# Two-layer cross-attention network on eight cores: the first stage relaid by halves of the heads and pairs of batches

## The diff under test

Loads: the first half of Wk comes by itself ahead of the first half of Wq; x comes in two pairs of batches, the second behind Wv. Only the first half of Wk and of Wq is transposed at first, and both products of a half (even and odd heads, which lie in the two halves of the 128 partitions) are issued alternately (`fused_pair`, 8 products of 64 rows in two banks). Products of zeros are put between: 8 at the start (before 6), 4, 1 and 5 behind the steps of the first stage. Keys 0 to 2 then come at once, the tokens of the first pair of batches, keys 3, and the transposes of the second halves. The second pair of weight products moves into slot 0 behind the first scores; with it VectorE's low parts of them, moments and normalisation of the second pair of batches. Those tokens are transposed in slot 1, between keys 6 and 7; the first values follow keys 7, the second wait for the tokens' low part. The copy of the second half of the transposed Wk goes from VectorE to ScalarE.

```diff
 HI8 = H // 2
-KEYS_AT = (2, 0, 4, 6, 4, 6, 0, 4)
+KEYS_AT = (2, 0, 4, 2, 6, 4, 0, 4)
+WQ_BANK = ((0, 6), (0, 1))
+WK_BANK = ((2, 7), (2, 3))
 ITEMS = 2 * NB
...
-        LD = sems("ld_", "x ident wq0 ctx wo0 wo1 up dn small0 small1")
+        LD = sems("ld_", "x0 x ident wq0 wk0 ctx wo0 wo1 up dn small0 small1")
         RAW = [sems(f"raw{s}_", "loaded hi lo") for s in range(3)]
...
             sp.dma_start(ident[:], a["ident"]).then_inc(LD["ident"], 16)
-            sp.dma_start(raw[0:CD, 1], a["L0_xattn_Wk"]).then_inc(RAW[1]["loaded"], 16)
+            sp.dma_start(raw[0:CD, 1, 0:BANK], a["L0_xattn_Wk"][:, 0:BANK]).then_inc(LD["wk0"], 16)
             sp.dma_start(raw[:, 0, 0:BANK], a["L0_xattn_Wq"][:, 0:BANK]).then_inc(LD["wq0"], 16)
             sp.dma_start(ctx_raw[:], a["ctx_768"].rearrange("b k d -> k b d")).then_inc(LD["ctx"], 16)
-            sp.dma_start(by_batch(x[:], NB), a["x"].rearrange("b t d -> t b d")).then_inc(LD["x"], 16)
+            sp.dma_start(by_batch(x[:, 0:PW], PAIR), a["x"][0:PAIR].rearrange("b t d -> t b d")).then_inc(LD["x0"], 16)
             sp.dma_start(raw[:, 0, BANK:], a["L0_xattn_Wq"][:, BANK:]).then_inc(RAW[0]["loaded"], 16)
+            sp.dma_start(raw[0:CD, 1, BANK:], a["L0_xattn_Wk"][:, BANK:]).then_inc(RAW[1]["loaded"], 16)
             sp.dma_start(raw[0:CD, 2], a["L0_xattn_Wv"]).then_inc(RAW[2]["loaded"], 16)
+            sp.dma_start(by_batch(x[:, PW:], PAIR), a["x"][PAIR:].rearrange("b t d -> t b d")).then_inc(LD["x"], 16)
             sp.dma_start(bo[0][:], all_rows(a["L0_xattn_bo"], P)).then_inc(LD["wo0"], 16)
...
                 for _ in range(n):
-                    T.matmul(bank(0, P, BANK), zeros[:, 0:P], zeros[:, 0:BANK], start=True, stop=True)
+                    T.matmul(bank(6, P, BANK), zeros[:, 0:P], zeros[:, 0:BANK], start=True, stop=True)
...
                 for b in range(NB):
-                    last = T.transpose(bank(5, CD, NK, b * NK), ctx_raw[:, b], ident[0:NK, 0:NK])
+                    last = T.transpose(bank(7, CD, NK, b * NK), ctx_raw[:, b], ident[0:NK, 0:NK])
                 last.then_inc(C["ctxT_psum"], 1)
...
                         if half == 0:
-                            pe.wait_ge(LD["wq0"], 16)
+                            pe.wait_ge(LD["wk0"] if s else LD["wq0"], 16)
                         else:
                             pe.wait_ge(RAW[s]["loaded"], 16 * (L + 1))
-                    last = T.transpose(bank(2 * s + c // 4, P, rows, c % 4 * rows), raw[0:rows, s, c * P:(c + 1) * P], ident[0:rows, 0:rows])
+                    last = T.transpose(bank((WQ_BANK, WK_BANK)[s][L][c // 4], P, rows, c % 4 * rows), raw[0:rows, s, c * P:(c + 1) * P], ident[0:rows, 0:rows])
                     if c % 4 == 3:
                         last.then_inc((K["wqT_psum"], K["wkT_psum"])[s], 1)
+
+            def fused_pair(half, b):
+
+                pe.wait_ge(K["wqT_sb"], half + 1)
+                pe.wait_ge(K["wkT_sb"], half + 1)
+                for i in range(HALF):
+                    m = HALF * half + i
+                    for odd in range(2):
+                        r = slice(DH * odd, DH * (odd + 1))
+                        last = T.matmul(bank(b + odd, CD, P, i * P), wkT[r, m * CD:(m + 1) * CD], wqT[r, m * P:(m + 1) * P],
+                                        start=True, stop=True)
+                        if i == HALF - 1:
+                            last.then_inc(K["f_psum"], 1)
...
                 if j < 2:
-                    if L == 0 and j == 1:
-
-                        pe.wait_ge(K["f_lo"], 4)
                     if L == 1:
...
                 if k == 0:
-                    for p in (4, 5):
-                        pe.wait_ge(K["kp_lo"], p - 1)
-                        keys(0, p, KEYS_AT[p])
+                    pe.wait_ge(K["kp_lo"], 3)
+                    fused_pair(1, 4)
+                    keys(0, 4, KEYS_AT[4])
+                    pe.wait_ge(K["f_lo"], 4)
+                    keys(0, 5, KEYS_AT[5])
                 if k == 1:
...
                     pe.wait_ge(K["kp_lo"], 5)
+                    tokens_T(0, 1)
+                    pe.wait_ge(K["kp_lo"], 6)
                     keys(0, 7, KEYS_AT[7])
-                    pe.wait_ge(K["kp_lo"], 6)
-                    for n in range(2):
-                        values(0, n, values_bank(0, n))
+                    values(0, 0, values_bank(0, 0))
+                    pe.wait_ge(X[0]["xnT_lo"], NPAIR)
+                    values(0, 1, values_bank(0, 1))
                 if k in WT_BEHIND:
...
             pe.wait_ge(C["warm"], 1)
-            warm(6)
+            warm(8)
             pe.wait_ge(LD["ident"], 16)
-            weights_qk_T(0, 1)
+            weights_qk_T(0, 1, 0)
+            warm(4)
             weights_qk_T(0, 0, 0)
+            warm(1)
             context_T()
-            fused(0, 0, 4)
-
-            pe.wait_ge(C["ctxT_lo"], 1)
-            fused(0, 1, 5)
+            fused_pair(0, 4)
+            warm(5)
+            keys(0, 0, KEYS_AT[0])
+            keys(0, 1, KEYS_AT[1])
+            keys(0, 2, KEYS_AT[2])
+            tokens_T(0, 0)
+            pe.wait_ge(K["kp_lo"], 1)
+            keys(0, 3, KEYS_AT[3])
+            pe.wait_ge(X[0]["xnT_lo"], 1)
             weights_qk_T(0, 0, 1)
-            tokens_T(0, 0)
-
-            pe.wait_ge(K["wkT_sb"], 2)
-            keys(0, 0, KEYS_AT[0])
-            tokens_T(0, 1)
-            pe.wait_ge(K["wqT_sb"], 2)
-            keys(0, 1, KEYS_AT[1])
-            pe.wait_ge(K["f_lo"], 2)
-            keys(0, 2, KEYS_AT[2])
-            pe.wait_ge(X[0]["xnT_lo"], 2)
-            keys(0, 3, KEYS_AT[3])
-            pe.wait_ge(K["kp_lo"], 2)
-            for q in (2, 3):
-                fused(0, q, q)
+            weights_qk_T(0, 1, 1)
             for k in range(ITEMS + 2):
...
                 act.wait_ge(K["wqT_psum"], 2 * L + q + 1)
-                S_.copy(wqT[:, q * BANK:(q + 1) * BANK], bank(q, P, BANK)).then_inc(K["wqT_sb"], 1)
+                S_.copy(wqT[:, q * BANK:(q + 1) * BANK], bank(WQ_BANK[L][q], P, BANK)).then_inc(K["wqT_sb"], 1)
...
             def x0_before(k):
-                if k < 2:
-                    for p in (4 + 2 * k, 5 + 2 * k):
+                if k == 0:
+                    for p in (4, 5):
                         keys(0, p, KEYS_AT[p])
+                if k == 1:
+                    keys(0, 6, KEYS_AT[6])
+                    tokens_hi(0, 1)
+                    keys(0, 7, KEYS_AT[7])
                 if (k, True) in VALUES[0]:
...
             act.wait_ge(C["ctxT_psum"], 1)
-            S_.copy(cT_h[:], bank(5, CD, KW)).then_inc(C["ctxT_hi"], 1)
+            S_.copy(cT_h[:], bank(7, CD, KW)).then_inc(C["ctxT_hi"], 1)
             for q in range(2):
                 fused(0, q, 4 + q)
+            keys(0, 0, KEYS_AT[0])
+            tokens_hi(0, 0)
+            for p in range(1, 4):
+                keys(0, p, KEYS_AT[p])
             queries_T(0, 1)
-            tokens_hi(0, 0)
-            for p in range(4):
-                keys(0, p, KEYS_AT[p])
-                if p == 0:
-                    tokens_hi(0, 1)
+            act.wait_ge(K["wkT_psum"], 2)
+            S_.copy(wkT[:, HALF * CD:], bank(WK_BANK[0][1], P, HALF * CD)).then_inc(K["wkT_sb"], 1)
             split_raw(2, 0, 0, halves(wv_h, 0, CD))
             for q in (2, 3):
-                fused(0, q, q)
+                fused(0, q, 2 + q)
             split_raw(2, 0, 1, halves(wv_h, 1, CD))
...
                 if L == 0 and k == 1:
-                    for p in (6, 7):
-                        keys_lo(0, p, KEYS_AT[p])
+                    keys_lo(0, 6, KEYS_AT[6])
+                    tokens_lo(0, 1)
+                    keys_lo(0, 7, KEYS_AT[7])
                 if k < ITEMS:
...
-            def keys_T(L):
-                for q in range(2):
+            def keys_T(L, halves=(0, 1)):
+                for q in halves:
                     dve.wait_ge(K["wkT_psum"], 2 * L + q + 1)
-                    V.tensor_copy(wkT[:, q * 4 * CD:(q + 1) * 4 * CD], bank(2 + q, P, 4 * CD)).then_inc(K["wkT_sb"], 1)
+                    V.tensor_copy(wkT[:, q * HALF * CD:(q + 1) * HALF * CD], bank(WK_BANK[L][q], P, HALF * CD)).then_inc(K["wkT_sb"], 1)
...
                 if k == 0:
-                    for p in (4, 5):
-                        keys_lo(0, p, KEYS_AT[p])
+                    for q in (2, 3):
+                        fused_lo(0, q, 2 + q)
+                    keys_lo(0, 4, KEYS_AT[4])
+                    moments(0, 1, (LD["x"], 16))
+                    keys_lo(0, 5, KEYS_AT[5])
+                    normalise(0, 1)
                 if k in WT_BEHIND:
...
             V.memset(zeros, 0.0).then_inc(C["warm"], 1)
-            keys_T(0)
-            for pr in range(NPAIR):
-                moments(0, pr, (LD["x"], 16))
+            keys_T(0, (0,))
             dve.wait_ge(C["ctxT_hi"], 1)
-            V.tensor_tensor(cT_l[:], bank(5, CD, KW), cT_h[:].bitcast(F32), ALU.subtract).then_inc(C["ctxT_lo"], 1)
```

(17 more changed lines are left out.)

## What the kernel has to compute

```python
x = x + xattn(layernorm(x), ctx, L0_xattn)   # 16 heads of 64, 128 tokens, 77 context rows of 96
x = x + moe_relu2(layernorm(x), L0_ffn)      # 16 experts, top 4, and a shared one
x = x + xattn(layernorm(x), ctx, L1_xattn)
x = x + attention_and_moe(layernorm(x), L1_ffn)

def xattn(x, context, Wq, Wk, Wv, Wo, bo):
    q, k, v = heads(x @ Wq), heads(context @ Wk), heads(context @ Wv)
    attn = softmax(einsum('bhid,bhjd->bhij', q, k) * 64 ** -0.5)
    return merge(einsum('bhij,bhjd->bhid', attn, v)) @ Wo + bo
```

## Where the time went without the edit

| | us |
|---|---|
| median of 3 runs (lowest, highest) | 216.9 (216.41, 217.47) |
| the profiled execution's own time | 217.56 |
| its span, slowest core (all cores) | 215.7 (213.2 to 215.7) |
| busy in the span: TensorE / VectorE / ScalarE / GpSimd | 197.4 / 164.5 / 131.4 / 81.9 |
| TensorE busy from 0 to 6.6, from 6.6 to 11.7, from 11.7 to 13.5 | 2.74, 5.02, 0.04 |
| TensorE and VectorE busy from 23.2 to 30.3 | 6.71, 6.80 |

### Its profile

How to read it: one execution, slowest core, us unless ns; L and a number is a source line. 1 busy time by engine, 2 the same in 40 slices (tenths; PEclk the granted TensorE clock), 3 DMA queues, 4 the chain that set the end, 5 groups by cost and what they waited for, 6 DMA issues and landing times.

```text
span 215.7 us, 3897 instructions; the slowest of 8 cores (213.2 to 215.7 us)
## 1 busy us (share of the span) xinstructions
PE 197.4 (91%) x1380; PEld 164.9 (76%) x1380; DVE 164.5 (76%) x336; ACT 131.4 (61%) x253; POOL 81.9 (38%) x100
## 2 busy tenths in 40 slices
PE   5769999999999998999879999888998999999994
PEld 1659976789988895667757779687798989868884
DVE  0265988787784898885987956948679998999882
ACT  2125785675470689664568765644287799958750
POOL 0030723444240111660527674664204508944100
PEclk9999999999999999999999999969999999999999
DMA  5997560000033000000251330312200000000001
GB/s 92 233 237 179 177 176 6 5 0 5 0 97 100 0 0 3 0 2 0 55 131 49 97 100 0 99 41 71 86 5 0 3 0 0 0 3 2 0 0 49
DMA packets 15289, 11.33 MB, mean 53 GB/s; under 512 B 3541, under 2 KB 13327, under 8 KB 15271
## 3 DMA queue, kind: packets, MB, share of 16 engines
q1 hardware_dynamic: 15271, 11.10, 19.6%
HBM read 10.83 MB, written 0.26 MB: 51 GB/s over the span
## 4 chain that ended last, share of the span: by engine, by line
PE 63%; DVE 18%; ACT 6%; issue 5%; DMA 4%; POOL 1%; SPq 1%; ACTq 0%; DVEq 0%
PE banks L75 12%; PE banks L77 11%; PE banks L76 11%; PE banks L550 6%; PE banks L520 5%; PE banks L502 5%; DMA x<-in_x 4%; PE banks L443 3%; DVE x_mx L1441 2%; DVE f_hl L1749 2%; DVE x_prob L1448 2%; DVE x_rs L1454 1%; DVE kp_l L1500 1%; PE banks L613 1%; DVE bn L1413 1%
## 5 line engine op out<-in xcount | busy, mean ns | idle before, releaser
L1885 POOL TENSOR_TENSOR x_prob<-x_prob,x_ri 128x308 f32<-128x308 f32 x32 | 22.0, 707 | 34.2 <-DVE x_ri L1456 34.2
L1749 DVE TENSOR_TENSOR f_hl<-f_h,f_hh 128x512 fp32r<-128x512 f32 x32 | 31.2, 985 | 2.4 <-ACT f_hh L1314 1.8
L1307 ACT ACTIVATE f_h<-banks,f_cols 128x256 f32<-128x256 f32 (+1 forms) x48 | 24.4, 544 | 10.1 <-PE banks L77 9.8
L1878 POOL TENSOR_TENSOR f_w_l<-raw,f_w_h 128x512 fp32r<-128x512 f32 x16 | 21.1, 1321 | 11.9 <-ACT f_w_h L1081 11.9
L75 PE MATMUL banks<-f_hh,f_w_h 128*128 128x256 f32 (+1 forms) x58 | 20.4, 352 | 1.5 <-DVE f_hl L1749 0.8
L1115 ACT COPY x_pT<-banks 77x512 f32<-77x512 f32 x32 | 17.1, 583 | 7.2 <-PE banks L502 7.1
L75 PE MATMUL banks<-xh,f_w_h 128*128 128x256 f32 (+1 forms) x58 | 20.2, 348 | 0.8 <-ACT f_h L1182 0.4
L76 PE MATMUL banks<-f_hl,f_w_h 128*128 128x256 f32 (+1 forms) x58 | 19.3, 333 | 0.0
L76 PE MATMUL banks<-xl,f_w_h 128*128 128x256 f32 (+1 forms) x58 | 19.3, 333 | 0.0
L77 PE MATMUL banks<-f_hh,f_w_l 128*128 128x256 f32 (+1 forms) x58 | 19.2, 331 | 0.0
L502 PE MATMUL banks<-ident,x_prob 128*77 128x128 f32 x128 | 18.5, 286 | 0.7 <-POOL x_prob L1885 0.4
(11 more groups left out here) (241 smaller groups left out, 507.0 us busy)
## 6 DMA issues: line engine op xcount, KB each, us to landing
raw<-in_L_ffn_W SPq DMA_DIRECT2D x8, 512.0 KB, 4.0
wo<-in_L_xattn_Wo SPq DMA_DIRECT2D x2, 512.0 KB, 7.8
raw<-in_L_xattn_Wk SPq DMA_DIRECT2D x2, 384.0 KB, 6.2
raw<-in_L_xattn_Wv SPq DMA_DIRECT2D x2, 384.0 KB, 7.1
raw<-in_L_xattn_Wq SPq DMA_DIRECT2D x2, 256.0 KB, 7.9
f_h<-in_L_ffn_up_w SPq DMA_DIRECT2D x1, 512.0 KB, 7.9
f_h<-in_L_ffn_down_w SPq DMA_DIRECT2D x1, 512.0 KB, 5.2
raw<-in_L_xattn_Wq SPq DMA_DIRECT2D x1, 512.0 KB, 6.5
```

The lines of the kernel that those rows point to most:

```text
L1307: last = S_.activation(h1[:, s % RING1, hs], bank(s % 2, P, hs.stop - hs.start, hs.start), ACT.Relu, bias=cols[:, c:c + 1])
L1749: V.tensor_tensor(hl1[:, b], h1[:, b], hh1[:, b].bitcast(F32), ALU.subtract).then_inc(M["h_lo"], 1)
L1878: G.tensor_tensor(lo[0:rows, ws], raw[0:rows, s, piece * BANK:(piece + 1) * BANK], hi[0:rows, ws].bitcast(F32), ALU.subtract).then_inc(RAW ...
L1885: G.tensor_tensor(prob[:, j % 3, hs], prob[:, j % 3, hs], ri[:, j % 2, hs].unsqueeze(2).broadcast_to([P, HALF, NK]), ALU.mult).then_inc(X[ ...
```

## Forecast, written ahead of the run

VectorE was taken to bound from 19.35 to 30.21 us, TensorE behind 30.3. An earlier start of 5.3, less 1.7 moved work and 2.9 new gaps, leaves 0.7 us: 216.1 us, range 214.3 to 218.0.

## Timing with the edit

The kernel now needs 1.0% more time.

| | before | changed |
|---|---|---|
| median, us | 217.19 (216.41 to 217.60, 4 runs) | 219.36 (218.86 to 220.14, 4 runs) |
| ratio to before, 95% interval | | 1.0103 [1.0067, 1.0139] |
| profiled execution, its own time / span | 217.56 / 215.7 | 219.0 / 217.2 |
| mean span of the 8 cores | 214.6 | 216.1 |
| mean of the 8 cores: start of the first low part of keys | 18.51 | 12.81 |

The kernel became 1.0% slower, though its first stage starts 5.7 us earlier. The last two rows were read from each core's VectorE timeline (`kp_l` and the third `x_mx`).

What follows compares the result with a forecast made beforehand.

Steps and rivals of the forecast that it cites:

- The early start: First stage: first keys at 12 to 13 us, their first low part at 13.7 to 14.4 instead of 19.35, 5.3 earlier.
- The moved work: Into VectorE's busy stretch: one pair's moments 0.7, its normalisation 0.6, one pair's tokens' low part 0.4; 1.7 us lost.
- The new waits: New gaps in VectorE's stretch: 1.0 for tokens behind keys 2, 0.9 first scores, 1.0 keys 4; 2.9 us lost.
- The clock: First stage, TensorE: filler brings the rise forward, 308-column products cost 0.14 not 0.26 us; if late, 218.4 us.
- That the gain reaches the end: Behind 30.3 us TensorE bounds, so whatever the last low part of keys gains, 0.7 us, should reach the end.

## Looking back

### Why the prediction was wrong

The prediction said 216.1 us, slightly faster, by a sum: the stage starts 5.3 us earlier, 1.7 us of work moves into VectorE's busy stretch, 2.9 us of new waits open in it, and 0.7 us is left at the last low part of keys (the 216.9 us known then less 0.7 is 216.2; the other 0.1 has no term). Measured was 219.36 us, 1.0% slower (ratio 1.0103 [1.0067, 1.0139]). Below, the stage is the time from the first low part of keys to the third maxima of the first layer, both on VectorE.

**The main cause of the outcome: VectorE's normalisation of the second pair of batches, which the change moved late, runs beside GpSimd's work on SBUF and takes 1.98 us instead of 0.60.** A second cause is the clock of TensorE, which fell in the stage; products of zeros that kept it up were worth 1.02 us of the stage. The normalisation sits on the chain that ended last, and the tokens' transposes, keys 7, their low part and the second maxima all wait for it. With only GpSimd's list reordered, so that it computes nothing large at that moment, the same two instructions took 0.60 us and the kernel 216.79 us, 0.9989 of before: the whole loss is gone with this one edit. The order of starts and ends points to one engine being held by the other: GpSimd started 0.08 us ahead (26.58 against 26.66), and VectorE's first instruction, 0.34 us when alone, ended 0.09 us behind GpSimd's. Of the stage the normalisation took 1.37 us: 20.95 against 19.59 on cores that the clock did not hold up, 20.89 against 19.52 with the clock kept up by products of zeros. Low parts taken from PSUM were not slowed beside the same GpSimd operations: in the old kernel two took 1.28 us from 23.38 on, with GpSimd's low part running from 22.95 to 24.24, and with GpSimd's list reordered they kept 1.29 and 0.80 us.

The Trainium skill, page "SBUF — State Buffer", section "Who interferes with whom", describes such a mechanism: `tensor_scalar` can enter a mode that uses the pair of SBUF ports that VectorE shares with GpSimd, and whoever has the pair keeps the other fully out for the whole instruction, while a VectorE instruction with at most one SBUF input outside such modes does not contend. By that rule a normalisation started behind GpSimd's low part does its work only once that is through. The trace agrees with the wait: 1.30 us, ending 0.09 us behind. It agrees less with a lock for the whole instruction, as the end came sooner than a full 0.34 us after; and in the old kernel a normalisation started at 13.94, 0.06 us behind GpSimd's `rstd` of 128x2 (13.88 to 14.57), took its usual 0.34 us.

Step by step:

- **The early start: right.** Forecast were the first keys at 12 to 13 and their first low part at 13.7 to 14.4; on the slowest core they came at 12.28 and 14.11. Over the cores the first low part starts 5.7 us earlier (18.51 to 12.81). x's first half landed at 10.84 there, later than the forecast 10, without harm.
- **The moved work: right as work, wrong as a price.** 1.7 us was counted with 0.6 for the normalisation, a price read where GpSimd stood idle. At its new place it cost 1.98. This step failed and made the kernel slower: 1.4 us of direct delay against a forecast gain of 0.7. The old kernel's trace had the price: at 137.76 the same two instructions take 1.61 us, the first of them 1.35, beside a low part of GpSimd.
- **The new waits: too small.** Three were named, 1.0 for tokens behind keys 2, 0.9 for the first scores and 1.0 for keys 4; the slowest core shows 0.81 + 0.15, 1.27 and 1.38, and 0.40 for rstd and 0.21 ahead of the last low part were not named. Together 4.2 us for 2.9, or 3.8 net of the 0.4 that the stretch held before. On the slowest core the stretch from the first to the last low part of keys grew from 10.86 to 17.48 us; the 6.6 us are 1.7 of moved work, 1.4 of dearer normalisation and 3.5 of waits (the list gives 3.8, as pieces of work overlap a little). So this step failed too: with the normalisation at its forecast price, 5.2 - 1.7 - 3.5 leaves nothing for the last low part, where 0.7 was forecast. With the second weight products put back ahead of the first scores, on top of the other two edits, the wait of 1.38 us went, and the stage became 0.74 us shorter.
- **The clock: right at the start, left out later.** The filler did bring the rise forward: the first keys' products cost 0.14 us each instead of 0.26. But the earlier stage leaves TensorE idle three times between 15 and 29 us (1.46, 1.48 and 1.36 us on the slowest core), and on every core the granted clock falls at one of them, to the lower of its two levels. On cores 0, 1 and 3 it fell in or just behind the third gap, 2.87 us long while TensorE waited for the slow normalisation; with GpSimd's list reordered no core had a gap above 1.53 us. Whether the longer gap made the fall dearer is not separated. On cores 0 to 3 the lower clock lasted beyond 30 us; on core 0 it cost 1.4 us in one wait (2.38 against 0.99). Products of zeros in those gaps kept it at 1.00, shortened the stage by 1.02 us as the mean of the cores, and alone brought the time from 219.36 to 218.57, a difference that the scatter of the times does not clear.
- **That the gain reaches the end: right as a link on average.** The third maxima came 1.57 us later in the changed kernel, and its mean span is 1.5 us longer. For a single core the link is loose: behind the third maxima it takes 180.5 or 182.1 us, the longer time where the granted clock fell again between 134 and 152 us.

With both causes removed the kernel takes 216.54 us, ratio 0.9965 [0.9940, 0.9989], 0.8 us under the old one, which looks like the forecast gain of 0.7. It is not shown to be the same gain. The third maxima come only 0.3 us before those of the old kernel, though in that run the first low part of keys started 0.5 us later than in the changed kernel. Behind them the profiled executions differ by the later fall of the clock (two cores of eight had it, five in the old kernel), and no run tells whether the reordering has a part in that.

The reordered GpSimd list gave 2.6 us in the times and 1.57 us at the third maxima. In the profiled executions (219.0 and 216.4 us) the difference can be followed on the slowest cores: their third maxima are 1.0 us apart (35.07 and 34.07), and 1.6 us lie behind them (182.1 and 180.5). With the reordered list none of the eight cores had the later fall of the clock, and with the changed kernel four had, the slowest among them. What stays open is why, and whether the edit or chance decided it.

### What to carry to other kernels

The duration of a VectorE instruction belongs to its place: before moving a `tensor_scalar` or copy between SBUF tensors, look at what GpSimd does in the new place, and if the two meet, reorder the list of the engine that has time to spare first. Look also at all places of the same instruction in the trace before: a long one among short ones shows the price of such a meeting. When a stage's start is brought forward by several microseconds but VectorE stays its bound, the gain can turn into idle gaps of TensorE, as here; list them, and price the stretch behind them at the lower clock as well. To tell such causes apart across cores whose loads land at different times, compare the time between two landmarks of each core, not absolute times, and core by core before the mean: here the cores that kept the higher clock gave the price of the normalisation by itself.

### What the runs showed of the hardware

A 128x128 fp32 `tensor_scalar` between SBUF tensors took 0.34 us alone, 1.30 us when a GpSimd `tensor_tensor` of 1.29 us had started 0.08 us before it, and 1.35 us when one of 1.27 us started with it; beside a GpSimd `tensor_tensor` of 128x2 elements and 0.69 us it still took 0.34. Fp32 subtractions with one operand in PSUM and one in SBUF took the same time beside such large operations as alone.

The granted clock fell on five cores of the changed kernel behind a gap of TensorE of 1.48 us, the second of two such gaps, and on three in or just behind a third gap, of 2.87 us. With GpSimd's list reordered the gaps were 1.47, 1.48 and 1.53 us on six cores, and behind them the clock fell on three and stayed up on three. It stayed up on all cores when products of zeros filled those gaps. Behind the first stage, a further fall between 134 and 152 us, on none to five of the eight cores of a profiled execution, went with 1.6 us more to the end.
